# Attention tiles 1 to 3 transposed by DMA, tile 0 by TensorE, and another order of the FFN banks

### What does this kernel compute?

```
def reference(x, ctx_512, g_xattn, g_ffn, Wq, bq, Wk, bk, Wv, bv, Wo, bo, ternary_weight, bias, act_scale):
    # layernorm: (x - mean) / sqrt(var + 1e-5), over the last axis
    q  = layernorm(x) @ Wq + bq;  k = ctx_512 @ Wk + bk;  v = ctx_512 @ Wv + bv    # 16 heads of 32
    a  = softmax(q @ k.T / sqrt(32)) @ v                                           # per batch and head
    x  = x + tanh(g_xattn) * (concat(a) @ Wo + bo)
    s  = maximum(act_scale, 1e-5)
    xq = clip(round(layernorm(x) / s), -127, 127) * s
    return x + tanh(g_ffn) * (xq @ (ternary_weight - 1).T + bias)
```

### Which lines change?

Tile 0 of each group goes on being transposed by TensorE. Tiles 1 to 3 are split in rows, before the transposition: ScalarE writes the high half of `att` and VectorE the low half into `att_hilo`, and one DMA transpose per tile, issued by SyncE, writes both into `attT`. The last group keeps the transposition by TensorE for all four tiles. FFN tiles 0 and 3 accumulate in `ps_tr[1]`, tiles 1 and 2 in the two banks of `ps_proj`. On VectorE, `low_p_last` is put before `low_qT(s + 1, 2)`, and the divisions, the FFN additions and the splits of the step's end have a new order. The waits follow from this. Left out of the diff are the aliases of the setup phase that lay in `attT_hi` and `attT_lo`, and the calls by ScalarE and VectorE outside the repeated step that follow the same pattern.

```diff
@@ -103,8 +103,8 @@
         pT_lo = sb("pT_lo", [P, PAIRS, GT], F16)
         rden = sb("rden", [P, T, HEADS], F32)
         att = sb("att", [P, T, D], F32)
-        attT_hi = sb("attT_hi", [P, C, GT], F16)
-        attT_lo = sb("attT_lo", [P, C, GT], F16)
+        att_hilo = sb("att_hilo", [P, T - 1, 2, D], F16)
+        attT = sb("attT", [P, T, 2, C, P], F16)
         y = sb("y", [P, T, D], F32)
         yq = sb("yq", [P, T, D], BF16)
         yqT = sb("yqT", [P, T, C, P], BF16)
...
@@ -203,6 +201,8 @@
         pv_done, rden_ready, att_ready = sem("pv_done"), sem("rden_ready"), sem("att_ready")
         att_transposed, attT_hi_ready, attT_ready = (
             sem(n) for n in ("att_transposed", "attT_hi_ready", "attT_ready"))
+        att_hi_ready, att_split = sem("att_hi_ready"), sem("att_split")
+        attT_landed = [sem(f"attT_landed{t}") for t in range(1, T)]
         res_biased, wo_done, x1_ready = sem("res_biased"), sem("wo_done"), sem("x1_ready")
         nmean2_done, sq2_done, ve2_done, rstd2_done, a2_done, ln2_done = (
             sem(n) for n in ("nmean2_done", "sq2_done", "ve2_done", "rstd2_done", "a2_done", "ln2_done"))
@@ -223,7 +223,13 @@
         def ffn_bank(g, t):
             if g == G0:
                 return score_bank(t)
-            return y_bank(g, t) if g == G1 and t >= 2 else ps_proj[:, t % 2, :]
+            if g == G1:
+                return y_bank(g, t) if t >= 2 else ps_proj[:, t % 2, :]
+            return ps_proj[:, t - 1, :] if t in (1, 2) else ps_tr[:, 1, :]
+
+        def attT_count(g, t):
+
+            return min(g, G1) + t + 1
 
         def kv_bank(n):
             return ps_score[:, (1 - n // 2) if n < C else (n - C) // 2, n % 2 * 512:(n % 2 + 1) * 512]
@@ -286,6 +292,13 @@
                                      src[rows, b // 2, :].rearrange("p (a e d) -> p a e d", e=2, d=DK)[:, :, h, :]
                                      ).then_inc(vb_ready, 16)
 
+            def transpose_att(s):
+                for t in range(1, T):
+                    sp.wait_ge(att_split, (T - 1) * s + t)
+                    sp.dma_start(attT[:, t, :, :, :].rearrange("p h c n -> p (h c) n"),
+                                 att_hilo[:, t - 1, :, :].rearrange("p h d -> p (h d)"),
+                                 transpose=True).then_inc(attT_landed[t - 1], 16)
+
             def step(s, b, slot, bank):
                 if has(s - 1) and has(s + 3):
                     sp.wait_ge(xn_ready, T * (s + 2))
@@ -301,6 +314,8 @@
                 if has(s - 1):
                     for n in range(2):
                         transpose_yq(s - 1, n)
+                transpose_att(s)
+                if has(s - 1):
                     sp.wait_ge(out_ready, T * s)
                     sp.dma_start(out_g[s - 1], res[:, 1 - slot, :, :]).then_inc(out_stored[1 - slot], 16)
 
@@ -383,7 +398,7 @@
 
             def transpose_max(s):
                 if has(s - 1):
-                    pe.wait_ge(attT_ready, T * (s - 1) + 3)
+                    pe.wait_ge(attT_ready, attT_count(s - 1, 0))
                 pe.wait_ge(max_ready, T * (s + 1))
                 for t in range(T):
                     last = pe.transpose(ps_tr[:, 0, 0:2 * P].bitcast(BF16)[:, t * P:(t + 1) * P],
@@ -428,11 +443,12 @@
 
             def transpose_att(s, t):
                 if t >= 2:
-                    pe.wait_ge(attT_ready, T * s + t - 1)
+                    pe.wait_ge(attT_ready, attT_count(s, t - 2))
                 else:
                     pe.wait_ge(maxT_ready, s + 1)
                     if s == G1:
-                        pe.wait_ge(attT_ready, T * s)
+                        pe.wait_ge(attT_ready, attT_count(G0, 0))
+                        pe.wait_ge(out_ready, T * G0)
                     elif has(s - 1):
                         pe.wait_ge(y_rounded, T * s)
                 pe.wait_ge(att_ready, T * s + t + 1)
@@ -443,13 +459,20 @@
             def project_out(g, s, t, ks=range(C)):
                 if t >= 2:
                     pe.wait_ge(x1_ready, T * g + t - 1)
-
-                pe.wait_ge(attT_ready, T * g + t + 1)
-                ts = slice(t * P, (t + 1) * P)
+                elif g == G1:
+                    pe.wait_ge(x1_ready, T * G0 + t + 3)
+                elif has(g - 1):
+                    pe.wait_ge(out_ready, T * (g - 1) + t + 2)
+                else:
+                    pe.wait_ge(qT_ready, C + t + 3)
+                if t == 0 or g == G1:
+                    pe.wait_ge(attT_ready, attT_count(g, t))
+                else:
+                    pe.wait_ge(attT_landed[t - 1], 16 * (g + 1))
                 for k in ks:
                     last = split_mm(ps_proj[:, t % 2, :],
-                                    ((attT_hi[:, k, ts], wo_hi[:, k, :]), (attT_hi[:, k, ts], wo_lo[:, k, :]),
-                                     (attT_lo[:, k, ts], wo_hi[:, k, :])), k == 0, k == C - 1)
+                                    ((attT[:, t, 0, k, :], wo_hi[:, k, :]), (attT[:, t, 0, k, :], wo_lo[:, k, :]),
+                                     (attT[:, t, 1, k, :], wo_hi[:, k, :])), k == 0, k == C - 1)
                 if ks[-1] == C - 1:
                     last.then_inc(wo_done, 1)
 
@@ -458,10 +481,12 @@
                     pe.wait_ge(y_rounded, T * g + t + 1)
                 elif g == G1:
                     pe.wait_ge(x1_ready, T * g + t + 3)
-                elif t >= 2:
-                    pe.wait_ge(out_ready, T * g + t - 1)
+                elif t == 0:
+                    pe.wait_ge(y_rounded, T * g + 3)
+                elif t == T - 1:
+                    pe.wait_ge(out_ready, T * g + 1)
                 else:
-                    pe.wait_ge(qT_ready, C * (s + 1) + t + 3)
+                    pe.wait_ge(qT_ready, C * (s + 1) + t + 2)
                 if g == G1 and t == T - 1:
                     pe.wait_ge(yqT_last, 16)
                 else:
@@ -478,12 +503,8 @@
                     if has(s):
                         if t == 0:
                             score_for_max(s, b, slot, 0)
-                    if t == 0 and has(s - 1):
-                        transpose_att(s - 1, 2)
                     if t < T - 1 and has(s):
                         score_for_max(s, b, slot, t + 1)
-                    if t == 0 and has(s - 1):
-                        transpose_att(s - 1, 3)
                 if has(s + 1):
                     project_q(s + 1, s, 1 - slot, 0, range(0, C // 2))
                 if has(s):
@@ -496,12 +517,10 @@
                     project_q(s + 1, s, 1 - slot, n + 1)
                 project_q(s + 1, s, 1 - slot, C - 1)
                 for t in range(T):
-                    if has(s - 1):
-                        feed_forward(s - 1, s, t)
-                    if has(s):
-                        apply_v(s, b, bank, t)
-                    if has(s) and t >= 2:
-                        transpose_att(s, t - 2)
+                    if t == 2:
+                        transpose_att(s, 0)
+                    feed_forward(s - 1, s, t)
+                    apply_v(s, b, bank, t)
 
 
             pe.wait_ge(masks_ready, 2)
@@ -577,16 +596,13 @@
             transpose_wt(1)
             for t in range(T):
                 apply_v(0, 0, 0, t)
-                if t >= 2:
-                    pe.wait_ge(wt_ready, t - 1)
-                    transpose_att(0, t - 2)
+                if t == 1:
+                    pe.wait_ge(wt_ready, 1)
+                    transpose_att(0, 0)
             run_steps(step)
-
 
             score_for_max(G1, B1, 1, 0)
             score_for_max(G1, B1, 1, 1)
-            transpose_att(G0, 2)
-            transpose_att(G0, 3)
             project_out(G0, G1, 0, range(0, 2))
             score_for_max(G1, B1, 1, 2)
             score_for_max(G1, B1, 1, 3)
@@ -672,15 +688,27 @@
                     act.wait_ge(y_rounded, T * g + t - 1)
                 elif t == 1 and has(g + 1):
                     act.wait_ge(maxT_ready, g + 2)
-                else:
-                    act.wait_ge(attT_ready, T * (g + 1))
+                elif g == G1:
+                    act.wait_ge(attT_ready, attT_count(G1, T - 1))
+                elif has(g - 1):
+                    act.wait_ge(out_ready, T * g)
                 nc.scalar.activation(y_bank(g, t), res[:, slot, t, :], ACT.Identity, scale=a2[:, t:t + 1],
                                      bias=nb2[:, t:t + 1]).then_inc(y_ready, 1)
 
             def high_attT(s, t):
-                act.wait_ge(att_transposed, T * s + t + 1)
-                copy(attT_hi[:, :, t * P:(t + 1) * P],
-                     ps_tr[:, t % 2, :].rearrange("p (c n) -> p c n", c=C)).then_inc(attT_hi_ready, 1)
+                act.wait_ge(att_transposed, attT_count(s, t))
+                copy(attT[:, t, 0, :, :], ps_tr[:, t % 2, :].rearrange("p (c n) -> p c n", c=C)).then_inc(attT_hi_ready, 1)
+
+            def high_att(s, t):
+                if has(s - 1):
+                    act.wait_ge(attT_landed[t - 1], 16 * s)
```

(75 more changed lines are left out.)

### Where does the old version spend its time?

One profiled execution on the slowest core, in us unless ns is written; L12 is line 12 of the kernel. 1 busy time (PEld: TensorE's weight loads), 2 busy tenths in 40 slices (PEclk: granted clock), 3 DMA queues, 4 the chain that ended last, 5 costly groups with the idle time before them and its releaser, 6 DMA issues.

```text
span 637.4 us, 12429 instructions
## 1 busy us (share of the span) xinstructions
PE 588.9 (92%) x4756; PEld 292.5 (46%) x4756; DVE 485.0 (76%) x1028; ACT 397.1 (62%) x614; POOL 418.7 (66%) x345
## 2 busy tenths in 40 slices
PE   2769899999999999999999999999999999999894
PEld 1324545445454544445454544545454444545451
DVE  5987687868687877868777786868788784858485
ACT  3746775675847566684847567584756668282751
POOL 4553839576684938668593957668493966557674
PEclk9898999999999999999999999999999999999998
DMA  8967231835447281835437192654629153412114
GB/s 301 264 163 190 83 66 35 249 58 196 86 139 152 59 240 34 222 80 188 101 87 203 34 252 46 212 78 143 139 68 240 34 166 60 148 18 91 60 34 165
DMA packets 128490, 82.60 MB, mean 130 GB/s; under 512 B 119088, under 2 KB 119600, under 8 KB 122544
## 3 DMA queue, kind: packets, MB, share of 16 engines
q1 hardware_dynamic: 128432, 81.81, 48.7%
HBM read 38.80 MB, written 16.78 MB: 87 GB/s over the span
## 4 chain that ended last, share of the span: by engine, by line
PE 32%; DVE 26%; ACT 26%; issue 9%; POOL 4%; DMA 2%; SPq 1%; DVEq 0%; ACTq 0%; POOLq 0%
PE ps_proj L346 23%; ACT p L657 9%; ACT pT_hi L659 8%; DVE res L883 5%; ACT qT_hi L641 4%; DVE nmax L845 3%; DVE res L852 3%; PE ps_tr L440 3%; POOL res L1145 3%; DVE pT_lo L828 3%; PE ps_score L379 2%; ACT ps_tr L677 2%; DVE qT_lo L840 2%; DVE a L868 2%; DVE attT_lo L899 2%
## 5 line engine op out<-in xcount | busy, mean ns | idle before, releaser
L346 PE MATMUL ps_proj<-xnT,wq_hi 128*128 128x512 f16 x512 | 155.1, 385 | 3.7 <-DMA xnT<-xn_hilo 3.7
L1134 POOL TENSOR_TENSOR pT_lo<-p,pT_hi 128x1024 f16<-128x1024 f32 x48 | 101.6, 2131 | 54.9 <-ACT pT_hi L659 54.9
L622 ACT ACTIVATE attT_hi<-ps_tr 128x512 f16<-128x512 f32 x64 | 38.0, 597 | 128.1 <-PE ps_tr L440 128.1
L1123 POOL TENSOR_TENSOR xn_hilo<-xn,xn_hilo 128x512 f16<-128x512 f32 x64 | 76.2, 1201 | 50.0 <-ACT xn_hilo L622 50.0
L346 PE MATMUL ps_proj<-wo_hi,attT_hi 128*128 128x512 f16 x256 | 97.5, 381 | 6.1 <-DVE attT_lo L899 6.1
L346 PE MATMUL ps_proj<-xnT,wq_lo 128*128 128x512 f16 x256 | 98.0, 383 | 0.0
L346 PE MATMUL ps_proj<-wo_lo,attT_hi 128*128 128x512 f16 x256 | 97.0, 379 | 0.0
L346 PE MATMUL ps_proj<-wo_hi,attT_lo 128*128 128x512 f16 x256 | 97.0, 379 | 0.0
L840 DVE SCALAR_TENSOR_TENSOR qT_lo<-ps_proj,bqk,qT_hi 128x512 f16<-128x512 f32 x64 | 48.0, 749 | 54.6 <-ACT qT_hi L641 54.6
L1145 POOL TENSOR_TENSOR res<-res,bias_b 128x512 f32<-128x512 f32 x64 | 79.5, 1272 | 11.9 <-DVE pT_lo L828 10.8
L1141 POOL TENSOR_TENSOR res<-res,bo_b 128x512 f32<-128x512 f32 x64 | 80.5, 1290 | 0.0
(11 more groups left out here) (118 smaller groups left out, 1189.2 us busy)
## 6 DMA issues: line engine op xcount, KB each, us to landing
res<-in_x SPq DMA_DIRECT2D x16, 1024.0 KB, 6.1
x_in<-in_x SPq DMA_DIRECT2D x15, 1024.0 KB, 7.1
out_x<-res SPq DMA_DIRECT2D x15, 1024.0 KB, 4.8
x_in<-in_x SPq DMA_DIRECT2D x2, 512.0 KB, 4.7
y<-in_L_xattn_Wq SPq DMA_DIRECT2D x1, 1024.0 KB, 8.0
pT_hi<-in_L_ffn_ternary_weight SPq DMA_DIRECT2D x1, 1024.0 KB, 6.3
att<-in_L_xattn_Wo SPq DMA_DIRECT2D x1, 1024.0 KB, 8.2
yqT<-yq SPq DMA_TRANSPOSE x33, 3.0
```

The lines of the kernel that those rows point to most:

```text
L346: last = pe.matmul(dst, lhsT, rhs, start=k0 and n == 0, stop=k1 and n == len(pairs) - 1)
L1123: gp.tensor_tensor(xn_hilo[:, t, 1, :], xn[:, t % 2, :], xn_hilo[:, t, 0, :], ALU.subtract).then_inc(xn_split, 1)
L1134: gp.tensor_tensor(pT_lo[:, 2 * c:2 * c + 2, :].rearrange("p a n -> p (a n)"), p32[:, c % 2, :], pT_hi[:, 2 * c:2 * c + 2, :].rearrange("p ...
```

### How long did it take before?

| what | before |
|---|---|
| time, median of 3 (lowest to highest) | 640.35 us (638.58 to 640.88) |
| the profiled execution: its time, its span in the trace | 639.16 us, 637.4 us |
| TensorE granted clock, mean | 0.989 of full speed |
| TensorE matmuls busy | 588.9 us, 92% of the span |
| VectorE busy | 485.0 us, 76% |
| ScalarE busy | 397.1 us, 62% |
| GpSimd busy | 418.7 us, 66% |
| DMA: packets, bytes, share of 16 engines' span | 128,490, 82.60 MB, 48.7% in the main queue |

### What did the forecast say?

The prediction took TensorE to bound the repeated step nearly alone. From 640.4 us it took off 26.6 (transposes) and 7 (reordering) and added 4 (late row maximum): 611 us, stated as 610, range 598 to 624.

### Faster or slower?

Run time went down by 0.72%.

| what | before | after |
|---|---|---|
| time, median of 5 runs each, taken side by side | 639.01 us | 634.97 us (634.0 to 635.87) |
| ratio after to before, 95% interval | | 0.9928 [0.9907, 0.995] |
| profiled execution: span in the trace | 637.4 us | 632.1 us |
| TensorE matmuls busy | 588.9 us | 565.2 us |
| VectorE busy | 485.0 us | 515.1 us |

The kernel is 0.7% faster, where 4.7% was forecast. TensorE's busy time fell by 23.7 us (a little less in truth: 29 of the FFN's 256 matmuls left no record in the trace after), VectorE's rose by 30.1 us. GpSimd, whose instructions the change does not touch, is busy 24.6 us longer: that is the first sign of where the gain went.

What follows compares the result with a forecast made beforehand.

Steps and rivals of the forecast that it cites:

- TensorE's transposes of three tiles in four go: TensorE, 15 groups: three tile transposes of 0.59 us removed per group, 26.6 us, nearly all on the engine setting the pace.
- the two added splits cost 0.6 us each: VectorE, ahead of the row maxima: two more splits of 512 columns, estimated 0.6 us each, 1.2 us a step.
- most of this hides behind TensorE: Repeated step: most of the added splits' 1.2 us was to hide behind the shorter TensorE work.
- the first row maximum being late by 0.3 us a step: VectorE's first row maximum releases the third score block late, by perhaps 0.3 us a step: 4 us added.
- the earlier place of the last probabilities' subtraction, with tile 0 divided first: VectorE, step's tail: value product and GpSimd start about 0.75 us earlier; half of 1 us wait back, 7 us over 14 steps.
- tile 1's DMA transpose lands just in time and the others with slack: Three DMA transposes a step, 3.0 us to landing; tile 1 wanted about 3.5 us after its split, others with slack.

### Why was the prediction wrong?

The main cause: the row splits that the change gives to VectorE (the subtractions of the low half of tiles 1 to 3, `att_hilo`) read both operands from SBUF and run while GpSimd adds the biases, and each of the two engines waits for the other. The three splits take 1.21, 1.25 and 0.95 us in a step, 0.69 each where GpSimd is quiet. With GpSimd's additions cut to one column the changed kernel took 612.6 us instead of 633.3 (both with plain copies in place of the DMA transposes, which alone changed the time by less than 2 us): 20.7 us. Of these, twelve steps are 1.36 us shorter each, 34.37 instead of 35.73 us, as much as the three splits lost; the rest lies mostly at the end of the run. The forecast was 610 us, the measured time 635: these 20.7 us are most of the 25 us between them. The same cut took 8.5 us off the kernel before, but by a wait of VectorE for the first bias addition, 0.72 us a step, that the changed kernel does not have.

- That TensorE's transposes of three tiles in four go, 26.6 us over the run, nearly all on the engine that sets the pace: the first half was right, the transposing matmuls fell from 256 to 76 and TensorE's busy time by about 23.7 us. The second half held only as long as TensorE set the pace. Between 150 and 550 us its waits rose from 10.6 to 25.2 us, so most of what was taken off came back as waiting for VectorE.
- That the two added splits cost 0.6 us each, and that most of this hides behind TensorE, the first row maximum being late by 0.3 us a step, 4 us in all: this is the step that failed. The price was read from a subtraction that met no GpSimd instruction that delayed it, and the bare size was nearly right: alone a split takes 0.69 us. What was not asked is what GpSimd does at that moment. Nor did it hide: the third score block waited about 0.9 us a step for the row maxima (10.2 us over eleven steps) and the second as long for the division of tile 3 (10.5 us). With the two last tiles divided into PSUM, so that their splits read one operand from there, the time fell from 633.3 to 621.3 us, with the same instructions on VectorE.
- That the earlier place of the last probabilities' subtraction, with tile 0 divided first, gives back about 0.5 us a step, 7 us: right in sign and size, with some luck. With the subtraction alone put back behind the first `low_qT` the changed kernel with plain copies took 643.2 us instead of 633.3, 0.65 us a step; 0.40 us of this is the value product's earlier start, as forecast, and 0.17 us the splits, which meet GpSimd otherwise. Yet it is a net figure: in the new place the instruction collides with GpSimd's clip and takes 2.00 us instead of 1.22. No run took that collision away and kept the place, and tile 0's earlier division was not undone by itself.
- That tile 1's DMA transpose lands just in time and the others with slack: right. It was issued at 325.06 us, the median landing is 3.0 us later, about 328.1, and TensorE began that tile's projection at 329.33, having itself waited 0.88 us for VectorE. No wait of TensorE in the repeated steps names these transposes, and with plain copies that land in 2.3 us the step was as long.
- The end was not counted: the last group's part lost 3.7 us, because no output projection hides VectorE's chain there, and TensorE stood idle for 1.35 and 2.49 us before its first two score blocks. A part of this is the collision as well: with the bias additions cut in both kernels, 2.5 us were lost there.

The sum as forecast makes a step of 34.26 us (36.37 less 29.6/14, from 26.6 and 7 taken off and 4 added); with the collisions with the bias additions away it was 34.37 us. The two agree in the sum and not in each term: TensorE still waited 0.6 us a step for the row maxima in that run, twice the 0.3 us forecast.

The Trainium skill names the resource: "SBUF — State Buffer", section "Who interferes with whom", says that a VectorE instruction with two SBUF inputs contends with a GpSimd instruction that reads SBUF, and one with at most one SBUF input, outside the two-port modes, does not. The traces agree: 0.69 us with one operand in PSUM beside the same GpSimd work that makes it 1.20 to 1.25 us with both in SBUF.

### What carries over to other kernels?

When an operand of VectorE's work moves from PSUM to SBUF, ask for each VectorE instruction how many operands it then reads from SBUF and what GpSimd runs at that time; a duration read from a quiet stretch is only a lower bound. Busy time that rises on an engine whose instructions were not touched (here GpSimd, 24.6 us) can show such a collision when no idle time does. Here, leaving an intermediate in a PSUM bank that is free at the time made two of the three splits cheap again, 12.0 us of 633.3 for no more work.

### What did the runs show of the hardware?

In these traces the waiting depends on which instruction starts first, and is not the same for all. GpSimd's power on 128 x 4 values takes 1.02 us when it starts 0.37 us ahead of VectorE's two-operand subtraction of the last probabilities, which then still takes 1.22 us (the changed kernel with plain copies and with the subtraction put back behind the first `low_qT`); where the subtraction is already pending or running, as in the changed kernel, the power takes 1.99 us and the subtraction, which starts 0.12 us behind the clip, 2.00 us. GpSimd's timeline in the kernel with the subtraction put back, 320 to 337 us, for the first case:

```profile
322.28 1.02 POOL L1143 TENSOR_TENSOR rstd<-ve,half 128x4 f32<-128x4 f32 x1
```

The kernel before shows the same, 1.02 us and 1.22 us. Why the short power does not hold VectorE up stays open; GpSimd's recorded spans are rough, and no run varied it.
